# The first tile's diagonals built on chip, idle products for TensorE, fewer scatters, and five low parts at other slots

## The chip, the cores and the metric

The kernel runs on all 8 cores of one Trainium2 chip. Each core has its own input of 1024 tokens by 128 channels and runs the same program; no data passes between cores. The metric is the device time in microseconds of the slowest core. In three runs the kernel before took 221.6, 222.93 and 222.95 us, median 222.93.

Names of engines: TensorE (PE in the profile; PEld is its weight load), VectorE (DVE), ScalarE (ACT), GpSimd (POOL) and SyncE (SP), which here only issues transfers.

## The reference, cut to what matters

The input is 8 sequences of 1024 tokens, 128 channels. One sequence goes to one core.

```python
x = x + attn(_layernorm(x), ...)
x = x + ffn(_layernorm(x), ...)

# attn, b = 8, l = 1024, 8 heads of 16 channels, 33 strides from -16 to 16
wp = silu(x @ w_wave + b_wave).reshape(b, l, 3, H)
freq  = sigmoid(wp[:, :, 0]) * 15 + 1       # averaged over heads
phase = tanh(wp[:, :, 1]) * 16
decay = sigmoid(wp[:, :, 2]) * 9.5 + 0.5
q = silu(x @ w_query + b_query).reshape(b, l, H, POS)
sample_pos = centers + stride_grid * freq_avg + phase_avg
idx = clip(int(sample_pos), 0, l - 1);  values = x[idx]
rel = abs(stride_grid) * freq_avg
scores = einsum(q, key_weight) * rel * SCALE
env = exp(-rel / clip(decay_avg, 0.1))
attn = softmax(where(mask, scores, -inf)) * env * mask
attn = attn / (attn.sum(-1) + 1e-8)
out = einsum(values, attn)
se = sigmoid(silu(out @ w_se1 + b_se1) @ w_se2 + b_se2)
return silu((out * se) @ w_out)

# ffn: a shared expert and 8 experts (128 -> 512 -> 128), the two best gated
```

## The kernel before, in words

**Attention without a gather.** For 64 tokens at a time (a window, `j`, 16 in all) the kernel computes the weight with which each of a span of source rows enters each of the 64 tokens and 8 heads. A window's source rows are cut into chunks of 128; a chunk of a window is a *slot*, and there are 72 (3, 4, 4, 5, 5, ... per window, so window 3 begins at slot 11, window 4 at slot 16). For each slot TensorE multiplies `features` (128 rows by 128 source columns) with a `diagonal` (128 rows by 1024, as two products of 512 columns, L844), ScalarE takes the exponential into `weight_slots` (L628), and TensorE multiplies the result with the rows (L864). Exponents are issued in groups of four slots, each ahead of the products of the group before. `features` has a top half, made by VectorE (`top_features`, L1222), and a bottom half, made by ScalarE (`bottom_features`, L638). Both read `away`, which VectorE makes for a token tile of 128 (two windows) in a round of ten pieces (`stage_of`, L1182 to L1213).

**The diagonal** holds, for each of the 64 tokens of a window, 8 values at its own place and zeros elsewhere, in a high and a low part. The values (`parts`) come from `slopes` (L1110 to L1118). They are written into zeroed DRAM by four small scatters a tile (`spread`, L380) and read back with 512 KB per window (`load_diagonal`, L428) into one of three buffers (`ND`). The zeros are written into DRAM by four transfers (L401, L405) from two zeroed buffers.

**The start.** `project` on TensorE (L779 to L794) turns x and projects it for the wave parameters; two idle products on `ident` (L769) come first. VectorE computes `geometry` from them. The normalized rows are turned (L763), multiplied with the query weights (L806), and the keys are summed (L813), once for each half of the tokens. In between, the high and low parts of weights are made: ScalarE copies a weight to its high part (`weights_high`, L576), TensorE computes the low part in a bank and ScalarE copies it (`weights_low_first`). Seven weights are done so (`EARLY`); the next three get their high part on ScalarE and their low part on VectorE (L1258) after windows 1 to 4 (`HIGH_AT`, `LOW_AT`), and eight more during the experts.

**Order.** `attention_plan` writes one list of steps; each engine takes its own steps from it in that order. A step `beside` a slot or `behind` a window stands in the queue of its engine right after that slot's exponential. `CHAIN` puts the steps of the first half's gate, output, second norm and routing (`post`) at slots 33 to 69. SP has one queue: moved rows (L419, L420), scatters, loads of diagonals and of weights. The experts (L931 to L953) follow on TensorE.

Of the kernel before, what the change touches and what calls it, by code (L numbers as in the profile page):

```python
# [8 lines left out]
def build_program(nc, x, w_proj, vectors, w_se1, b_se1, w_se2, b_se2, w_out, w1, w2, gate_w, gates_dram, diag_dram, out):  # L9
# [57 lines left out]
    EARLY, LATE = 7, 8  # L67
# [6 lines left out]
    HIGH_AT = [1, 2, 3]  # L74
    LOW_AT = [2, 3, 4]
# [14 lines left out]
    WARM_UPS = 2  # L90

    ctx = ExitStack()
    with ctx:
# [19 lines left out]
        centring = sb("centring", [P, P])  # L113
        negated = sb("negated", [P, P], F32R)
# [53 lines left out]
        def terms_of(hf, a):  # L168
# [75 lines left out]
        vec_ps = ahead_ps[:, 0:NW + 2]  # L244
        key_sums = [ahead_ps[:, 64 * (i + 1):64 * (i + 1) + NTH * NH] for i in range(2)]
# [7 lines left out]
                 "cleared cleared_odd parts_ready parts_out_even parts_out_odd away_ready nearest_in nearest_ready top_ready bottom_ready "  # L253
# [128 lines left out]

        with nc.Block(no_gpsimd_drain=True) as block:

            @block.sync
            def _(sp):
# [13 lines left out]
                for r in range(2):  # L400
                    sp.dma_start(diag_dram[r], diagonal[:, 0].bitcast(F32)).then_inc(s["cleared"], 16)  # L401
                for n in range(FIRST_RAWS):
                    load_weights(n)
                for r in range(2, 4):
                    sp.dma_start(diag_dram[r], diagonal[:, ND - 1].bitcast(F32)).then_inc(s["cleared_odd"], 16)  # L405
# [580 lines left out]
            def _(dve):  # L986
# [419 lines left out]
                for i in range(PIECES):  # L1406
                    windows(0, i)
# [74 lines left out]
```

## Time and profile before

| | before |
|---|---|
| median of three runs | 222.93 us |
| the profiled execution | 222.96 us |
| its span (core 2, the slowest) | 221.3 us |
| spans of the cores | 217.2 to 221.3 us |
| TensorE busy | 203.3 us, 92% |
| VectorE busy | 161.2 us, 73% |
| ScalarE busy | 156.8 us, 71% |
| POOL busy | 55.9 us, 25% |
| DMA | 22.03 MB, mean 100 GB/s |

The span runs from the first to the last instruction of a core. Busy time of TensorE is modelled from pipelined products, so 92% is not 92% of its peak. In the rows further down, L844 is line 844 of the kernel; an engine's idle time stands in square brackets with what ended it; PEclk is the granted clock as a share of 2.4 GHz. A helper has one line for all its calls: L571 is every plain copy of ScalarE, L763 every group of four turned blocks.

### The profile page before, as it was taken

To read this page: it belongs to the slowest core of one execution; us is meant where nothing else is said; L and a number is where in the kernel's file an instruction comes from. 1 tells how busy PE (TensorE), PEld (TensorE's weight loads), DVE (VectorE), ACT (ScalarE), POOL (GpSimd) and SP (SyncE) were. 2 spreads that over 40 slices of the span, in tenths; PEclk is the share of its full clock that TensorE was granted. 3 is DMA by queue.
4 is the path that set the end of the run, shared out by engine and by line. 5 is a ranking of instruction groups with operands and counts; after the bars stand their busy time and mean duration, and the time that the engine had idled before them with its cause. 6 is when DMAs were issued, how large, how long until landed. Compare 5 with 4: busy or idle time off the path is not lost.

```text
span 221.3 us, 4879 instructions; the slowest of 8 cores (217.2 to 221.3 us)
## 1 busy us (share of the span) xinstructions
PE 203.3 (92%) x1317; PEld 149.7 (68%) x1317; DVE 161.2 (73%) x405; ACT 156.8 (71%) x291; POOL 55.9 (25%) x53
## 2 busy tenths in 40 slices
PE   6897756999999889899899999999999999999993
PEld 2874324777777446666578668888887888888882
DVE  6636888879978955877289579999888556666662
ACT  2267682699996586786697677778677777777760
POOL 4305110210220100200025266456122203333332
PEclk9999996599999999999999999989999999999999
DMA  4999633946453233230555011102110311111301
GB/s 143 268 251 207 154 105 124 264 135 184 121 172 102 95 101 95 98 96 4 193 89 198 0 49 52 41 8 47 47 50 8 91 47 52 47 47 47 96 3 47
DMA packets 15053, 22.03 MB, mean 100 GB/s; under 512 B 6146, under 2 KB 7715, under 8 KB 15027
## 3 DMA queue, kind: packets, MB, share of 16 engines
q1 hardware_dynamic: 14497, 21.45, 34.4%
q10 hardware_dynamic: 530, 0.26, 0.4%
q8 instruction: 12, 0.20, 0.4%
q14 instruction: 14, 0.11, 0.2%
HBM read 18.01 MB, written 2.79 MB: 94 GB/s over the span
## 4 chain that ended last, share of the span: by engine, by line
PE 78%; DMA 5%; DVE 5%; issue 4%; ACT 3%; SPq 3%; DVEq 0%; ACTq 0%
PE bank L844 14%; PE bank L931 8%; PE bank L947 8%; PE bank L953 8%; PE bank L952 8%; PE bank L932 7%; PE bank L933 7%; PE bank L864 7%; DMA x_in<-in_x 2%; PE bank L763 2%; DMA operands<-diagonals 2%; PE bank L794 1%; SPq L380 1%; DMA diagonals<-parts 1%; PE bank L883 1%
## 5 line engine op out<-in xcount | busy, mean ns | idle before, releaser
L1363 DVE TENSOR_TENSOR operands<-weightT,operands 128x512 fp32r<-128x512 f32 x72 | 57.2, 804 | 25.2 <-ACT operands L708 23.6
L704 ACT ACTIVATE weightT<-bank 128x512 f32<-128x512 f32 x72 | 43.4, 603 | 19.7 <-PE bank L933 18.7
L844 PE MATMUL bank<-operands 128*128 128x512 f32 x144 | 42.2, 434 | 6.0 <-DMA operands<-diagonals 4.7
L708 ACT ACTIVATE operands<-bank 128x512 fp32r<-128x512 f32 x72 | 43.2, 599 | 0.0
L551 POOL TENSOR_TENSOR acc<-acc,work 128x512 f32<-128x512 f32 x15 | 26.0, 1731 | 57.0 <-DVE work L1386 57.0
L844 PEld LDWEIGHTS bank<-operands 128*128 128x128 f32 x144 | 27.5, 204 | 17.1 <-issue 12.2
L931 PE MATMUL bank<-xT_hi,w_hi 128*128 128x512 f32 x72 | 29.6, 410 | 0.5 <-ACT operands L708 0.5
L952 PE MATMUL bank<-operands,w_hi 128*128 128x512 f32 x72 | 28.8, 401 | 0.0
L947 PE MATMUL bank<-operands,w_hi 128*128 128x512 f32 x72 | 28.8, 399 | 0.0
L953 PE MATMUL bank<-operands,w_lo 128*128 128x512 f32 x72 | 28.7, 399 | 0.0
L932 PE MATMUL bank<-xT_lo,w_hi 128*128 128x512 f32 x72 | 28.7, 399 | 0.0
L933 PE MATMUL bank<-xT_hi,w_lo 128*128 128x512 f32 x72 | 28.6, 398 | 0.0
L628 ACT ACTIVATE weightT<-bank 128x512 f32<-128x512 f32 x42 | 23.0, 593 | 5.0 <-PE bank L844 4.7
L538 POOL TENSOR_SCALAR work<-columns,token 128x640 int16<-128x640 int16 (+1 forms) x6 | 7.1, 1183 | 45.3 <-DVE work L1189 45.3
L931 PEld LDWEIGHTS bank<-xT_hi,w_hi 128*128 128x128 f32 x72 | 13.7, 190 | 5.9 <-issue 3.0
L947 PEld LDWEIGHTS bank<-operands,w_hi 128*128 128x128 f32 x72 | 13.7, 190 | 3.5 <-issue 0.3
L933 PEld LDWEIGHTS bank<-xT_hi,w_lo 128*128 128x128 f32 x72 | 13.7, 190 | 3.3
L953 PEld LDWEIGHTS bank<-operands,w_lo 128*128 128x128 f32 x72 | 13.7, 190 | 3.2
L952 PEld LDWEIGHTS bank<-operands,w_hi 128*128 128x128 f32 x72 | 13.7, 190 | 3.2
L932 PEld LDWEIGHTS bank<-xT_lo,w_hi 128*128 128x128 f32 x72 | 13.7, 191 | 2.9
L628 ACT ACTIVATE acc<-bank 128x512 f32<-128x512 f32 x20 | 11.1, 597 | 3.5 <-PE bank L844 3.3
L515 POOL TENSOR_TENSOR w_lo<-sums,w_hi 128x512 fp32r<-128x512 f32 x4 | 5.8, 1460 | 28.3 <-DVE w_hi L1392 28.3
(223 smaller groups left out, 299.0 us busy)
## 6 DMA issues: line engine op xcount, KB each, us to landing
operands<-diagonals SPq DMA_DIRECT2D x16, 512.0 KB, 4.0
work<-gates_by_expert SPq DMA_DIRECT2D x16, 256.0 KB, 3.2
stage<-in_w SPq DMA_DIRECT2D x10, 256.0 KB, 7.3
diagonals<-operands SPq DMA_DIRECT2D x4, 512.0 KB, 9.1
sums<-in_w SPq DMA_DIRECT2D x4, 256.0 KB, 3.4
moved<-in_w SPq DMA_DIRECT2D x3, 256.0 KB, 7.7
diagonals<-parts SPq DMA_DIRECT2D x32, 4.0 KB, 2.6
moved<-xn SPq DMA_DIRECT2D x1, 420.0 KB
```

Of the source, the lines that this page charges most:

```text
L551: G.tensor_tensor(acc[:, half], acc[:, half], scaled[:, m % 2], ALU.add).then_inc(s["summed"], 1)
L628: nc.scalar.activation(weight_slots[n % len(weight_slots)], turn[n % NX][:], ACT.Exp).then_inc(s["weights_ready"], 1)
L704: nc.scalar.activation(hid[:, n % NHID], ups[n % len(ups)][:], ACT.Silu)
L708: nc.scalar.activation(hid_hi[:, m % 2, k], ups[n % len(ups)][:], ACT.Silu).then_inc(s["hidden_hi"], 1)
L844: ins = nc.tensor.matmul(turn[n % NX][:], features[:, j % NF, cols], diagonal[:, j % ND, a * NH * HB:(a + 1) * NH * HB], start=a == 0, sto ...
L931: nc.tensor.matmul(ps, w_hi[:, e, units], xT_hi[:, half], start=True, stop=False)
L932: nc.tensor.matmul(ps, w_hi[:, e, units], xT_lo[:, half], start=False, stop=False)
L933: nc.tensor.matmul(ps, w_lo[:, e, units], xT_hi[:, half], start=False, stop=True).then_inc(s["up_done"], 1)
L947: nc.tensor.matmul(ps, w_hi[:, g, units], hi, start=k == 0, stop=False)
L952: nc.tensor.matmul(ps, w_hi[:, g, units], lo, start=False, stop=False)
L953: nc.tensor.matmul(ps, w_lo[:, g, units], hi, start=False, stop=k == NHC - 1).then_inc(s["down_done"], 1)
L1363: V.tensor_tensor(hid_lo[:, m % 2, k], hid[:, n % NHID], hid_hi[:, m % 2, k].bitcast(F32), ALU.subtract).then_inc(s["hidden_lo"], 1)
```

## The change

- The diagonals of the first token tile (windows 0 and 1) are not scattered and loaded but built. `twice` and `fold` are made from `ident`. TensorE multiplies `twice` with the first tile's parts (`spread_parts`), so that each of the 128 rows has the values of its token; VectorE selects the rows' own parts (`select_parts`), then VectorE builds the two halves of window 0's diagonal, and POOL the two of window 1's (`build_diagonal`: `fold` times `selected`, 128x512 each).
- `features` always has the top half in the first 64 rows and the bottom half in the others; diagonals in DRAM are laid out to match, and a tile is scattered with two transfers in place of four.
- One zeroed buffer in place of two; all four clears read it. SP scatters the second tile first, and the moved rows come after the third tile's scatter.
- Idle products: six on the zeroed buffer before `ident` is there, four ahead of the first turned rows, two ahead of the first queries and two ahead of the key sums (before: two on `ident`).
- The first queries come ahead of the first low part on TensorE, and ahead of the second high part on ScalarE. The test of which samples lie inside, for the first tile, comes after the first slopes.
- `EARLY` is 5 in place of 7, `HIGH_AT` is [3, 5, 8, 9, 10] and `LOW_AT` [4, 6, 9, 10, 11].

```diff
     USE = [a * (NE + 1) + e for e in [NE] + list(range(NE)) for a in range(2)]
 
 
-    EARLY, LATE = 7, 8
+    EARLY, LATE = 5, 8
     NSTAGED = NG - LATE
     FIRST_RAWS = 5
 
 
     LATE_HIGH_AT = [1 + 3 * n for n in range(LATE)]
 
-    HIGH_AT = [1, 2, 3]
-    LOW_AT = [2, 3, 4]
+    HIGH_AT = [3, 5, 8, 9, 10]
+    LOW_AT = [4, 6, 9, 10, 11]
 
     QUERY_AT = {4: "keys", 5: "slopes", 12: "small weights", 14: "ends"}
 
...
         def columns_of(t):
             return slice(0, P * max(window(2 * t)[3], window(2 * t + 1)[3]))
 
+        def loads_up_to(j):
+
+            return j // ND + (j % ND >= 2)
+
+        def build_diagonal(eng, b, a):
+
+            to = diagonal[:, b, a * NH * HB:(a + 1) * NH * HB].rearrange("p (l h) -> p l h", h=NH)
+            return eng.tensor_tensor(to, fold[:].unsqueeze(2).broadcast_to([P, HB, NH]),
+                                     selected[:, b, a].unsqueeze(1).broadcast_to([P, HB, NH]), ALU.mult)
+
         def raw_arrived(eng, n):
             eng.wait_ge(raw_loaded[n], 16)
 
         def spread(eng, t):
 
             for b in range(2):
-                for f in range(2):
-                    row = (2 * (t % 2) + b) * P + (b ^ f) * HB
-                    to = bass.AP(tensor=diag_dram.tensor, offset=row * 2 * NH * HB,
-                                 ap=[[2 * NH * HB + NH, HB], [NH * HB, 2], [1, NH]])
-                    eng.dma_start(to, parts[b * HB:(b + 1) * HB, t, :, f, :].bitcast(F32)
-                                  ).then_inc(parts_out[t % 2], 16)
+                to = bass.AP(tensor=diag_dram.tensor, offset=(2 * (t % 2) + b) * 2 * P * NH * HB,
+                             ap=[[NH * HB + NH, HB], [HB * NH * HB, 4], [1, NH]])
+                eng.dma_start(to, parts[b * HB:(b + 1) * HB, t].rearrange("p a f h -> p (a f) h").bitcast(F32)
+                              ).then_inc(parts_out[t % 2], 16)
 
         with nc.Block(no_gpsimd_drain=True) as block:
 
...
                 def load_diagonal(j):
 
                     t = j // 2
-                    sp.wait_ge(parts_out[t % 2], 64 * (t // 2 + 1))
+                    sp.wait_ge(parts_out[t % 2], 32 * ((t + 1) // 2))
                     if j >= ND:
                         sp.wait_ge(s["exponents"], SLOTS_BEFORE[j - ND + 1])
-                    sp.dma_start(diagonal[:, j % ND].bitcast(F32), diag_dram[2 * (t % 2) + j % 2]
+                    src = bass.AP(tensor=diag_dram.tensor, offset=(2 * (t % 2) + j % 2) * 2 * P * NH * HB,
+                                  ap=[[NH * HB, P], [P * NH * HB, 2], [1, NH * HB]])
+                    sp.dma_start(diagonal[:, j % ND].rearrange("p (a n) -> p a n", a=2).bitcast(F32), src
                                  ).then_inc(diag_loaded[j % ND], 16)
 
-                move_rows()
-                sp.wait_ge(s["cleared"], 32)
+                sp.wait_ge(s["cleared"], 64)
                 sp.wait_ge(s["parts_ready"], 1)
-                spread(sp, 0)
-                load_diagonal(0)
-                load_diagonal(1)
-                sp.wait_ge(s["cleared_odd"], 32)
                 spread(sp, 1)
-                for j in range(2, NJ):
-                    if j % 2 and (j + 1) // 2 < NT:
-                        t = (j + 1) // 2
-                        if t == NTH:
+                for t in range(1, NT):
+                    load_diagonal(2 * t)
+                    if t + 1 < NT:
+                        if t + 1 == NTH:
                             sp.wait_ge(s["parts_ready"], 2)
-                        for used in (2 * t - 4, 2 * t - 3):
-                            sp.wait_ge(diag_loaded[used % ND], 16 * (used // ND + 1))
-                        spread(sp, t)
-                    load_diagonal(j)
-                    if j == 2:
+                        if t > 1:
+                            for used in (2 * t - 2, 2 * t - 1):
+                                sp.wait_ge(diag_loaded[used % ND], 16 * loads_up_to(used))
+                        spread(sp, t + 1)
+                    if t == 1:
+                        move_rows()
+                    load_diagonal(2 * t + 1)
+                    if t == 1:
                         for n in range(NRAW, NSTAGED):
                             load_weights(n)
 
...
                 for i in range(2):
                     reciprocal_root(slice(i * NTH, (i + 1) * NTH), (s["var_ready"], i + 1), "rstd_ready")
                 sampled(slice(2, NT))
+                pool.wait_ge(s["parts_selected"], 1)
+                build_diagonal(G, 1, 0)
+                build_diagonal(G, 1, 1).then_inc(s["built_second"], 1)
                 for what, n in plan:
                     if what == "weights low" and n >= NSTAGED:
                         weights_low(n)
...
                 act.dma_start(vec_row[:], vectors.rearrange("(a n) -> a n", a=1)).then_inc(s["row_loaded"], 16)
                 act.wait_ge(s["setup_consts"], 1)
                 nc.scalar.activation(gap[:], minus_half[:, 0:NTH], ACT.Tanh)
+                for f in range(2):
+                    ins = copy(twice[:, :, f], ident[:].rearrange("p (b q) -> p b q", b=2))
+                ins.then_inc(s["twice_ready"], 1)
                 turned()
                 normalize(0)
                 waves()
                 turned_rows(0)
                 weights_high(0)
                 wave_parameters()
+                queries(0)
                 weights_high(1)
-                queries(0)
                 weights_low_first(0)
                 weights_high(2)
                 normalize(1)
                 weights_low_first(1)
+                weights_low_first(2)
                 turned_rows(1)
                 weights_high(3)
-                weights_low_first(2)
                 queries(1)
+                weights_low_first(3)
                 for n in range(4, EARLY):
                     weights_high(n)
-                    weights_low_first(n - 1)
-                weights_low_first(EARLY - 1)
+                    weights_low_first(n)
                 for j in range(2):
                     bottom_features(j)
                 for what, n in plan:
...
                 def warm_up(n, ps):
 
                     for _ in range(n):
-                        nc.tensor.matmul(ps[:], ident[:], ident[:].unsqueeze(1).broadcast_to([P, 4, P]), start=True, stop=True)
+                        nc.tensor.matmul(ps[:], diagonal[:, ND - 1, 0:P], diagonal[:, ND - 1, 0:NH * HB], start=True, stop=True)
 
                 def project():
 
+                    pe.wait_ge(s["zeroed"], 1)
+                    warm_up(WARM_FIRST, turn[3])
                     pe.wait_ge(s["ident_ready"], 1)
-                    warm_up(WARM_UPS, turn[3])
                     pe.wait_ge(x_loaded[0], 16)
                     turn_four(lambda t: x_in[:, t, :], turn[0], "x_turned")
                     pe.wait_ge(s["centring_ready"], 1)
...
                                                start=True, stop=True)
                     ins.then_inc(s["key_summed"], 1)
 
+                def spread_parts():
+
+                    pe.wait_ge(s["twice_ready"], 1)
+                    pe.wait_ge(s["parts_ready"], 1)
+                    for b in range(2):
+                        ins = nc.tensor.matmul(first_parts[:, b], twice[:, b].rearrange("p f q -> p (f q)"),
+                                               parts[:, 0].bitcast(F32), start=True, stop=True)
+                    ins.then_inc(s["parts_spread"], 1)
+
                 def weights_low_first(n):
 
                     raw_arrived(pe, n)
...
                                      ).then_inc(s["down_done"], 1)
 
                 project()
+                warm_up(WARM_ROWS, low_ps[1])
                 turn_rows(0)
+                warm_up(WARM_SHORT, low_ps[1])
+                queries(0)
                 weights_low_first(0)
-                queries(0)
+                warm_up(WARM_SHORT, low_ps[1])
+                sum_keys(0)
                 weights_low_first(1)
-                sum_keys(0)
+                spread_parts()
                 weights_low_first(2)
                 turn_rows(1)
                 weights_low_first(3)
...
                             dve.wait_ge(s["bottom_ready"], 2 * t - 2)
                         V.tensor_tensor(away[:, t % 2, w], apart[:, w], size[:, w], ALU.max).then_inc(s["away_ready"], 1)
 
+                def select_parts():
+
+                    dve.wait_ge(s["parts_spread"], 1)
+                    for f in range(2):
+                        rows = slice(f * HB, (f + 1) * HB)
+                        ins = V.tensor_copy(selected[rows], first_parts[rows, :, :, f])
+                    ins.then_inc(s["parts_selected"], 1)
+
                 def top_features(j):
 
                     w, own = slice(0, window(j)[3] * P), slice(j % 2 * HB, (j % 2 + 1) * HB)
...
                 keyed(0)
                 samples(slice(0, 2))
                 slopes(0)
+                inside(slice(0, 2))
                 extremes(slice(0, 2))
                 for i in range(PIECES):
                     windows(0, i)
+                    if ROUND[i] == "stride":
+                        select_parts()
+                    elif ROUND[i] == "place":
+                        dve.wait_ge(s["parts_selected"], 1)
+                        build_diagonal(V, 0, 0)
+                    elif ROUND[i] == "half steps":
+                        build_diagonal(V, 0, 1).then_inc(s["built_first"], 1)
                 for j in range(2):
                     top_features(j)
                 keyed(1)
```

## Rows read from the trace of the kernel before

**Rows 1.** Cores: span and mean granted clock.

```profile
core 2: 221.3 us, clock 0.970
```

**Rows 2.** Chain of waits, core 2, 14 to 46 us: start, length, what.

```profile
30.76 4.48 DMA operands<-diagonals
...
35.38 4.61 PE bank L844 x10
```

**Rows 3.** Windows, core 2: busy us by engine, granted clock (PEclk), DMA share, GB/s.

```profile
6.30:13.40 7.10, 7.10 (x33) 6.85 (x34) 3.52 (x24) 2.81 (x7) 2.02 (x2) 1.00 0.98 225
...
34.80:44.50 9.70, 9.12 (x32) 7.14 (x36) 7.87 (x30) 5.17 (x9) 1.36 (x1) 0.50 0.59 164
```

**Rows 4.** Timeline of TensorE, core 2: start, us, line, names, count, idle before.

```profile
9.99 3.45 PE L794 MATMUL bank<-centred_w,acc 128*128 128x24 f32 x16
...
16.53 1.51 PE L806 MATMUL bank<-weightT,proj_w 128*128 128x512 f32 x2
...
51.72 2.11 PE L844 MATMUL bank<-operands 128*128 128x512 f32 x8
...
107.38 0.47 PE L931 MATMUL bank<-xT_hi,w_hi 128*128 128x512 f32 x1
```

**Rows 5.** Waits of TensorE, core 2, 50 to 107 us: total, times, longest.

```profile
PE bank L883 <- DVE mix L1292: 1.1, 1, 1.1
PE bank L844 <- ACT weightT L628: 0.9, 2, 0.5
PE bank L763 <- DVE stage L1008: 0.8, 1, 0.8
PE bank L864 <- ACT weightT L628: 0.7, 1, 0.7
PE bank L844 <- ACT acc L628: 0.4, 1, 0.4
```

**Rows 6.** Timeline of VectorE, core 2.

```profile
16.27 0.35 DVE L1088 TENSOR_REDUCE wave_sum<-mix 128x24 f32<-128x192 f32 x1 [0.98 <-ACT mix L600]
...
19.56 0.69 DVE L1072 SCALAR_TENSOR_TENSOR x<-weightT,x 128x512 f32<-128x512 f32 x1 [1.25 <-ACT x L621]
...
28.95 0.43 DVE L1213 TENSOR_TENSOR work<-work 128x512 bf16<-128x512 uint16 x1
...
45.03 0.49 DVE L1213 TENSOR_TENSOR work<-work 128x640 bf16<-128x640 uint16 x1
...
46.90 0.54 DVE L1222 TENSOR_SCALAR operands<-work,token 64x640 fp32r<-64x640 bf16 x1
...
74.47 0.69 DVE L1292 TENSOR_TENSOR mix<-mix,bank 128x512 f32<-128x512 f32 x1
```

**Rows 7.** Chain of waits, core 2, 48 to 52 us.

```profile
50.73 1.06 PE bank L864 x32
```

**Rows 8.** Timeline of VectorE and of POOL, core 2, in the experts.

```profile
116.10 0.68 DVE L1363 TENSOR_TENSOR operands<-weightT,operands 128x512 fp32r<-128x512 f32 x1
117.00 1.48 DVE L1363 TENSOR_TENSOR operands<-weightT,operands 128x512 fp32r<-128x512 f32 x1 [0.23 <-ACT operands L708]
...
116.32 1.61 POOL L515 TENSOR_TENSOR w_lo<-sums,w_hi 128x512 fp32r<-128x512 f32 x1 [1.63 <-DVE w_hi L1392]
```

**Rows 9.** Timelines of TensorE and VectorE, core 0.

```profile
8.15 2.04 PE L794 MATMUL bank<-centred_w,acc 128*128 128x24 f32 x16
11.48 1.09 PE L763 MATMUL bank<-ident,xn 128*128 128x128 f32 x4 [1.29 <-ACT xn L607]
...
14.50 1.91 PE L806 MATMUL bank<-weightT,proj_w 128*128 128x512 f32 x2
...
49.77 2.11 PE L844 MATMUL bank<-operands 128*128 128x512 f32 x8
...
42.97 0.49 DVE L1213 TENSOR_TENSOR work<-work 128x640 bf16<-128x640 uint16 x1
```

**Rows 10.** Timeline of ScalarE, core 2.

```profile
94.02 0.60 ACT L571 ACTIVATE xT_hi<-bank 128x512 fp32r<-128x512 f32 x1 [1.61 <-PE bank L763]
```

More of the change, by code:

```diff
@@ L88, in build_program @@
     PIECES = 10
-    WARM_UPS = 2
+    WARM_FIRST, WARM_ROWS, WARM_SHORT = 6, 4, 2
     ctx = ExitStack()
@@ L113, in build_program @@
         centring = sb("centring", [P, P])
+        twice = sb("twice", [P, 2, 2, HB])
+        fold = sb("fold", [P, HB])
+        selected = sb("selected", [P, 2, 2, NH])
         negated = sb("negated", [P, P], F32R)
@@ L399, in _ @@
                 sp.wait_ge(s["zeroed"], 1)
-                for r in range(2):
-                    sp.dma_start(diag_dram[r], diagonal[:, 0].bitcast(F32)).then_inc(s["cleared"], 16)
+                for r in (2, 3):
+                    sp.dma_start(diag_dram[r], diagonal[:, ND - 1].bitcast(F32)).then_inc(s["cleared"], 16)
                 for n in range(FIRST_RAWS):
                     load_weights(n)
-                for r in range(2, 4):
-                    sp.dma_start(diag_dram[r], diagonal[:, ND - 1].bitcast(F32)).then_inc(s["cleared_odd"], 16)
+                for r in (0, 1):
+                    sp.dma_start(diag_dram[r], diagonal[:, ND - 1].bitcast(F32)).then_inc(s["cleared"], 16)
                 small = [(se1_w[:], w_se1), (se2_w[:], w_se2), (out_w[:], w_out), (gate_wT[:], gate_w),
@@ L631, in bottom_features @@
                 def bottom_features(j):
-                    w, own, other = (slice(0, window(j)[3] * P), slice(j % 2 * HB, (j % 2 + 1) * HB),
-                                     slice((1 - j % 2) * HB, (2 - j % 2) * HB))
+                    w, own = slice(0, window(j)[3] * P), slice(j % 2 * HB, (j % 2 + 1) * HB)
                     act.wait_ge(s["away_ready"], j // 2 + 1)
@@ L637, in bottom_features @@
                         act.wait_ge(s["exponents"], SLOTS_BEFORE[j - NF + 1])
-                    nc.scalar.activation(features[other, j % NF, w], away[own, j // 2 % 2, w], ACT.Identity,
+                    nc.scalar.activation(features[HB:P, j % NF, w], away[own, j // 2 % 2, w], ACT.Identity,
                                          bias=less_kmin[own, j // 2:j // 2 + 1]).then_inc(s["bottom_ready"], 1)
@@ L1010, in zeros @@
                 def zeros():
-                    for zero in (diagonal[:, 0], diagonal[:, ND - 1]):
-                        ins = V.memset(zero.bitcast(F32), 0.0)
-                    ins.then_inc(s["zeroed"], 1)
+                    V.memset(diagonal[:, ND - 1].bitcast(F32), 0.0).then_inc(s["zeroed"], 1)
                     V.memset(ones[:], 1.0).then_inc(s["ones_ready"], 1)
@@ L1025, in matrices @@
                     V.tensor_scalar(negated[:], ident[:], -1.0, None, ALU.mult).then_inc(s["negated_ready"], 1)
+                    seq(V.tensor_tensor(fold[:], ident[:, 0:HB], ident[:, HB:P], ALU.add))
                 def first_norm():
@@ L1128, in samples, with inside @@
                     step_of(V.tensor_tensor(at, at, over(centers[:, tiles], of), ALU.add))
-                    step_of(V.tensor_tensor(at, at, over(phase[:, tiles], of), ALU.add))
+                    seq(V.tensor_tensor(at, at, over(phase[:, tiles], of), ALU.add))
+                def inside(tiles):
+                    at, ok = pos[:, tiles], valid[:, tiles]
+                    seq.wait()
                     step_of(V.tensor_scalar(ok, at, 0.0, None, ALU.is_ge))
@@ L1221, in top_features @@
                         dve.wait_ge(s["exponents"], SLOTS_BEFORE[j - NF + 1])
-                    V.tensor_scalar(features[own, j % NF, w], away[own, j // 2 % 2, w], kmax[own, j // 2:j // 2 + 1], 0.0,
+                    V.tensor_scalar(features[0:HB, j % NF, w], away[own, j // 2 % 2, w], kmax[own, j // 2:j // 2 + 1], 0.0,
                                     ALU.subtract, ALU.min).then_inc(s["top_ready"], 1)
```

10 lines of the change are left out of this document (8 added, 2 removed).

## The prediction, made before the result was known

> **What bounds the kernel now.** I read the core table first. The slowest core is core 2, 221.3 us [rows 1]; its execution took 222.96 us, so 1.7 us lie outside the span, and the median shown is 222.93: for this purpose the same number. Then the chain of waits. Up to 28 us it runs through ACT and SP, then through the scatter of the first tile and the load of the first diagonal (4.5 us), and only then does TensorE begin the exponents, at 35.38 [rows 2]. The granted clock shows the second half of that cost: after 4.7 us without work TensorE is at 0.50, which is 1.2 GHz, and stays there to about 44.6 [rows 3], so ten exponent products take 0.46 us each. The timeline gives the marks: the exponents of slot 16 begin at 51.72 and the experts at 107.38 [rows 4]. From slot 16 on, attention took 55.7 us, of which TensorE waited 3.9 in five places [rows 5]; core 0 has the same five waits, and the same length between slot 16 (49.77 [rows 9]) and its experts. The experts' 111 us are TensorE's own, and the change touches nothing there. So the change is worth what it moves slot 16, less what it adds to those five places.
>
> **What decides slot 16.** Slot 16 is the first of window 4, which needs the features of the third token tile. VectorE finishes `away` of that tile at 45.5 and the top half at 47.44 [rows 6]. ScalarE's bottom half is queued ahead of the exponential of slot 11, and the product of slot 11 is queued ahead of slot 16 on TensorE. The first route needs 1.92 from `away` (to 47.44), the second a bottom half (0.75), an exponential (0.6 [rows 10]), a product (0.3) and the signals between them: 2.05 for both. Before, TensorE came 4 us later than that, so VectorE was hidden. That cover is what the change uses up.
>
> **Part 1: the diagonals on chip.** The wait for the load goes (4.7 us idle, and a start at 1.2 GHz). What is late next is VectorE, which made its first `away` at 29.4 [rows 6] and now does more before it:
> - Two selects of 64x32 from PSUM, each below the 0.35 of VectorE's reduction of 192 columns [rows 6] and above nothing: 0.15 each by their width, 0.3 together (0 to 0.7).
> - Two builds of 128x512 from two operands in SBUF, start to start 0.6 to 0.7 (the like subtraction takes 0.68 [rows 8]): 1.3.
> - Two builds on POOL, 1.3 to 1.75 each by the like POOL subtraction, lie beside exactly these VectorE operations. The low part of hidden units, 0.68 alone, takes 1.48 beside a POOL subtraction of 1.61 [rows 8]: VectorE loses 0.8. I take 0.7 for each build, since operands and size agree but some operations beside them are single-operand ones: 1.4, between 0 (no collision) and 3.2 (both POOL operations whole). The Trainium skill's page "SBUF — State Buffer" says the port pair shared by the two engines is an exclusive lock, the loser blocking fully; by that rule the loss could be 3.2 in place of 1.4, and the sum 1.8 more.
> - The one memset fewer (0.9) falls in VectorE's slack before x arrives: nothing. `fold`, `inside` (a move of 0.6) and two ScalarE copies of `ident` before 7 us: nothing. `spread_parts` on TensorE: four passes of little width, 0.6, ready before the select asks. But the low part of weight 2, the second turned rows and the second queries are queued behind it; they have 3 us of slack, since the two low parts fewer (EARLY 7 to 5) give ScalarE four operations of 0.6 [rows 10] back before its first bottom half.
>
> **Part 2: the idle products and the new order.** On core 2 the projection ran at little over half the pace of core 0 (16 small products 3.45 us [rows 4], against 2.04 there [rows 9]; the granted clock is recorded as 1.00 [rows 3], so only the durations tell) and ended at 13.4. Four idle products at 0.46 now stand before the turned rows: 1.8 later. ScalarE's copy of them stands ahead of the wave parameters, so VectorE's geometry starts at about 17.9 and not at 16.27 [rows 6], and its 2.05 us end at 20.0. The queries move ahead of the first low part, which pays most back: ready at 18.2 against 18.04. VectorE's key products start at 20.0 and not at 19.56: 0.4 later. The six first idle products end near 5.0 (2.3 plus 6 times 0.46), and x comes on core 2 at 6.1, so TensorE is idle ahead of it. On core 0 it is the other way round: TensorE waited 1.3 for the normalized rows [rows 9], the idle products fit in there, and queries begin near 12.9 in place of 14.50.
>
> **Sum to slot 16, core 2.** VectorE later by 0.4 + 0.3 + 1.3 + 1.4 = 3.4. `away` of tile 2: 45.5 + 3.4 = 48.9, plus 2.05 gives 51.0, against 51.72: **0.7 earlier**. TensorE by itself could be there at 46 (start at 33.7 when the first features are done, 16 exponents of 0.51 [rows 4], 12 products of 0.265 [rows 7], key sums 0.9), so nearly all of the 4.7 us comes back as a wait for VectorE.
>
> **Part 3: the low parts.** Five, not three, and at slots 20 to 55. Those taken away at slots 10, 15 and 20 lay under TensorE, which did not wait there: no gain. The new ones:
> - Slot 30, before the denominators. VectorE runs nearly without a pause from there to the product at 74.47 [rows 6], for which TensorE then waits 1.1 [rows 5]: +0.6.
> - Slot 45, the high copy on ScalarE (0.5 start to start), ahead of the exponential for which TensorE waits 0.4: +0.5. Its low part on VectorE falls into an idle stretch before the gate.
> - Slot 50, VectorE, between the variances and the second normalization, for which TensorE waits 0.8: +0.6.
> - Slot 55, VectorE; the copy of xT_hi, which began at 94.02 right after its product [rows 10], must now wait for the last of the five: +0.45, with one of TensorE's waits for the exponentials (0.5) right behind.
> Together **+2.15**, from 1.0 if later waits swallow half to 2.6 if each costs its full mean.
>
> **Part 4: transfers.** Half as many scatters on SP, 512 KB loads cut into twice as many runs of 2 KB, and the moved rows (4 issues of 0.8 to 1.0) behind the second scatter. The diagonal of window 3 is asked for at about 35 and lands at 39.7, wanted at 42: cover of 2 us. The moved rows are wanted in the fifties. Nothing; if a load took 2 us longer it would show at slot 11, still ahead of VectorE's limit.
>
> Total: 222.96 - 0.7 + 2.15 = **224.4 us**.
>
> **Rivals.**
> (B) Every core projects at core 0's pace [rows 9]. There the queries end near 13.8 in place of 16.41 [rows 9], so the slopes come some 2.5 earlier; `inside` returns 0.6. VectorE is later by 3.0 - 1.95 = 1.05: `away` 43.5 + 1.05, slot 16 at 46.6, on a core with x 0.7 later 47.3. 222.96 - 4.4 + 2.15 = 220.7. For it: half the cores did this before. Against: the slowest core decides, and the idle products now end before x.
> (C) Slower. While TensorE waits for VectorE between slots 11 and 16 (46 to 51) it is idle as long as it was before 35.38, and its clock falls, now where it bounds. A stretch like core 2's 9.8 us at half pace costs up to 4.9, a third of it 1.7: 226 to 229, middle 227. [...] Against: the exponents of slots 12 to 15 and three products run within that stretch, so it is less empty than the 4.7 us before.
> (E) VectorE keeps up and the clock stays high, slot 16 at 46.0: 219.4. The Trainium skill's page "TensorE: Matmul & The Clock Gate", section "HAM oscillation — how this bites in real kernels", tells of waits for transfers that send the array back to half clock; by that rule removing the wait brings 5.7 at once. The trace agrees on the fall [rows 3]; what speaks against the gain is the time of `away` [rows 6].
> (D) The late low parts hide, or the change as a whole exchanges one wait for an equal one: 222.3.
>
> **Chances.** Forecast 0.40 (its own range 223.0 to 226.0), B 0.25, E 0.10, D 0.10, C 0.15. A change of 1% is about what the measurement can tell from none: 220.7 and 225.2. Faster: E and half of B, 0.25. Slower: C and a fifth of the forecast, 0.23. The rest, 0.52, within. The range goes from E to the near half of C: 219.0 to 226.6.
>
> **What would show it.** First exponent near 33.7 with no wait on a transfer; a new TensorE wait near slot 11 or 16 for an operation of VectorE or ScalarE; slot 16 near 51 on the slowest core, and below 48 on those that projected at core 0's pace; slot 16 to experts 57.8 in place of 55.7, with three of the waits [rows 5] grown by 0.6, 0.5 and 0.6. The prediction is wrong if slot 16 comes below 48 everywhere (B or E), or if a clock of 0.50 stands beyond slot 16 (C).

## The result, and the profile after

The changed kernel takes 228.82 us (median of 10 runs; before, beside it, 222.94): 1.028 times as long, 95% interval 1.025 to 1.031. It is slower; the forecast was 224.4, and 228.8 lies outside the range of 219.0 to 226.6. The profiled execution took 228.12 us. Its cores, the slowest and the fastest:

```profile
core 1: 220.4 us, clock 0.961
...
core 3: 226.6 us, clock 0.965
```

Against core 2 of before [rows 1] the slowest core is 5.3 us longer. Three marks on TensorE split this: the exponents of slot 16; the first product of the first half's chain, which waits for the mix (L915, before L883); and the first product of the experts.

| slowest core, us | slot 16 at | slot 16 to mix | mix to experts | experts and end |
|---|---|---|---|---|
| before, core 2 | 51.7 | 23.59 | 32.07 | 113.9 |
| after, core 3 | 53.5 | 25.04 | 34.68 | 113.4 |
| difference | +1.8 | +1.45 | +2.6 | -0.5 |

Before, the two middle numbers are the same on all eight cores within 0.06 us. The chain of waits of core 3 (start, length, what) shows what stands ahead of slot 16:

```profile
47.33 0.50 DVE work L1244
...
49.95 0.73 DVE sums L1289
...
50.77 0.74 DVE sums L1291
...
51.59 0.04 ACT sums L665
...
52.16 0.59 ACT acc L643
...
52.88 0.44 PE bank L896 x8
...
53.47 2.09 PE bank L876 x8
```

No transfer stands in it: VectorE, then ScalarE. `away` of tile 2 is done at 50.0, and slot 16 comes 3.4 behind it, not 2.05, because the exponential of the boundary terms (L665) stands ahead of the exponential of slot 11 on ScalarE and waits for two operations that VectorE makes after `away` (L1289, L1291). The waits of TensorE from 50 us on, same core (total, times, longest), answer to [rows 5]. The first stands ahead of the product of slot 11, and so ahead of slot 16; the others stand behind it:

```profile
PE bank L896 <- ACT acc L643: 2.3, 1, 2.3
PE bank L915 <- DVE mix L1340: 2.1, 1, 2.1
PE bank L896 <- ACT weightT L643: 1.2, 2, 0.7
PE bank L876 <- ACT weightT L643: 1.1, 1, 1.1
PE bank L876 <- ACT acc L643: 0.9, 1, 0.9
PE bank L780 <- DVE stage L1044: 0.9, 1, 0.9
```

Before there was no wait like the first in this stretch, and the other five rows were 1.1, 0.7, 0.9, 0.4 and 0.8: 2.3 us more. The windows of 52 to 56 and 79 to 83 us show the rest (the columns are those of [rows 3]; core 3, then core 5, whose slot 16 came at 51.5):

```profile
52.00:56.00 4.00, 2.96 (x35) 2.12 (x39) 3.73 (x12) 3.95 (x10) 0.88 (x1) 1.00 0.28 84
79.00:83.00 4.00, 4.00 (x10) 2.43 (x8) 2.88 (x8) 3.10 (x6) 0.00 (x0) 0.57 0.05 4
```

```profile
52.00:56.00 4.00, 4.00 (x39) 2.73 (x37) 3.35 (x12) 3.95 (x8) 0.00 (x0) 0.57 0.00 0
79.00:83.00 4.00, 3.56 (x42) 2.15 (x40) 3.13 (x7) 3.82 (x7) 0.00 (x0) 1.00 0.49 134
```

A granted clock of 0.50 is 1.2 GHz; 0.57 is a window of which the greater part ran at 1.2 GHz. Seven of eight cores have such a stretch behind slot 16: cores 0, 2 and 5 near 52 us, cores 3, 4 and 7 near 80, core 6 at both places, core 1 nowhere. Before, no core had any there. Core 3 falls after its 2.1 us wait for the mix, core 5 after 3.5 us of waiting ahead of the product of slot 11. A wait of 2.1 us for the mix stands on all eight cores, and only on four of them is it followed by a fall; what decides this is open. The eight exponent products of slots 16 to 19 on core 5 take 3.3 us at the low clock in place of 2.1.

### The profile page after: what moved, and what is told of

It is laid out like the page before. It is cut to its first block, busy times and chain, and to the rows that moved or that the text cites. A ratio compares the mean times of both kernels' runs of the same rounds, so it can differ in the third digit from the quotient of the medians.

```text
span 226.6 us, 4878 instructions; the slowest of 8 cores (220.4 to 226.6 us)
## 1 busy us (share of the span) xinstructions
PE 204.3 (90%) x1325; PEld 151.2 (67%) x1325; DVE 165.1 (73%) x411; ACT 156.7 (69%) x291; POOL 59.7 (26%) x55
## 4 chain that ended last, share of the span: by engine, by line
PE 72%; DVE 13%; issue 7%; ACT 3%; DMA 3%; DVEq 1%; ACTq 0%
PE bank L876 11%; PE bank L963 8%; PE bank L979 7%; PE bank L985 7%; PE bank L984 7%; PE bank L965 7%; PE bank L964 7%; PE bank L896 6%; DMA x_in<-in_x 3%; PE bank L780 2%; PE bank L812 1%; DVE work L1237 1%; PE bank L915 1%; DVE operands L1270 1%; PE bank L919 1%
## 5 line engine op out<-in xcount | busy, mean ns | idle before, releaser
L1411 DVE TENSOR_TENSOR operands<-weightT,operands 128x512 fp32r<-128x512 f32 x72 | 57.8, 812 | 25.2 <-ACT operands L722 23.8
L876 PE MATMUL bank<-operands 128*128 128x512 f32 x144 | 41.4, 428 | 3.9 <-ACT operands L652 1.8
L563 POOL TENSOR_TENSOR acc<-acc,work 128x512 f32<-128x512 f32 x15 | 27.0, 1800 | 55.0 <-DVE work L1434 54.9
L876 PEld LDWEIGHTS bank<-operands 128*128 128x128 f32 x144 | 26.8, 200 | 15.3 <-issue 10.6
L984 PE MATMUL bank<-operands,w_hi 128*128 128x512 f32 x72 | 28.7, 399 | 0.0
L652 ACT ACTIVATE operands<-work,less_kmin 64x640 fp32r<-64x640 bf16 (+2 forms) x16 | 12.4, 776 | 3.8 <-DVE work L1253 3.1
```

Source lines behind the costliest of these rows:

```text
L563: G.tensor_tensor(acc[:, half], acc[:, half], scaled[:, m % 2], ALU.add).then_inc(s["summed"], 1)
L876: ins = nc.tensor.matmul(turn[n % NX][:], features[:, j % NF, cols], diagonal[:, j % ND, a * NH * HB:(a + 1) * NH * HB], start=a == 0, sto ...
L984: nc.tensor.matmul(ps, w_hi[:, g, units], lo, start=False, stop=False)
L1411: V.tensor_tensor(hid_lo[:, m % 2, k], hid[:, n % NHID], hid_hi[:, m % 2, k].bitcast(F32), ALU.subtract).then_inc(s["hidden_lo"], 1)
```

## The experiments

Ratios are to the kernel before on the same chip, run beside each kernel. Its own median lay between 221.9 and 223.1 us there, so kernels are compared by the ratio and not by the microseconds. "Mix" and "experts" stand for the two middle columns above, on the slowest core of the profiled run.

| kernel | us | ratio (95%) | slot 16 | mix | experts |
|---|---|---|---|---|---|
| after | 228.82 | 1.028 (1.025 to 1.031) | 53.5 | 25.0 | 34.7 |
| lows_undone | 225.76 | 1.017 (1.014 to 1.021) | 53.3 | 25.0 | 32.9 |
| lows_alone | 225.69 | 1.015 (1.010 to 1.021) | 50.8 | 25.1 | 34.7 |
| lows_sooner | 223.11 | 1.005 (1.002 to 1.008) | 50.2 | 25.5 | 32.9 |
| term_later | 227.70 | 1.026 (1.023 to 1.029) | 52.6 | 26.1 | 34.7 |
| fill_wait | 228.75 | 1.032 (1.029 to 1.035) | 53.6 | 25.2 | 34.7 |
| no_pool_build | 226.97 | 1.019 (1.013 to 1.026) | 52.6 | 25.0 | 34.7 |
| no_row_fill | 227.02 | 1.018 (1.011 to 1.024) | 52.8 | 26.2 | 34.7 |
| warm_nine | 227.73 | 1.025 (1.019 to 1.031) | 52.7 | 26.2 | 33.8 |
| x_first | 227.64 | 1.021 (1.016 to 1.026) | 52.4 | 26.3 | 34.7 |
| act_build | 228.15 | 1.025 (1.018 to 1.032) | 54.5 | 24.7 | 33.8 |
| fill_before | 222.42 | 1.002 (0.999 to 1.006) | 52.4 | 23.6 | 32.1 |
| before_x_first | 222.55 | 1.002 (0.999 to 1.005) | 52.6 | 23.6 | 32.1 |
| fill_x_first | 222.43 | 1.002 (0.998 to 1.005) | 52.0 | 23.6 | 32.1 |
| combined | 223.26 | 1.006 (1.003 to 1.009) | 50.8 | 25.0 | 32.9 |

**The low parts: undone, alone, and sooner.** On the changed kernel, and the other way round on the kernel before:

```diff
-    EARLY, LATE = 5, 8
+    EARLY, LATE = 7, 8
...
-    HIGH_AT = [3, 5, 8, 9, 10]
-    LOW_AT = [4, 6, 9, 10, 11]
+    HIGH_AT = [1, 2, 3]
+    LOW_AT = [2, 3, 4]
```

> The changed kernel with EARLY 7, HIGH_AT [1, 2, 3] and LOW_AT [2, 3, 4] as before; all else of the change stays. Theory A (the late low parts are the larger part of the loss): slot 16 stays near 53.5 on the slowest core, slot 16 to the experts falls from 59.7 to about 56.5, near 225.6 us. Rival B (the low parts cost the forecast 2.15, and the rest of the +4.1 behind slot 16 is the half clock that follows the waits ahead of slot 16): about 57.6 from slot 16 to the experts, near 226.7. Rival C (they are hidden, the loss behind slot 16 is something else): 228.8.

> The kernel before with EARLY 5, HIGH_AT [3, 5, 8, 9, 10] and LOW_AT [4, 6, 9, 10, 11] and nothing else of the change. Slot 16 stays at 51.7 on the slowest core. Theory A: 222.9 + 3.2 = 226.1 us, with waits of TensorE for the mix (2.1), for exponentials (0.9 and 1.1) and for the experts' xT as in the changed kernel. Rival B: 225.1. Rival C: 222.9.

Alone on the kernel before they cost 3.4 us (1.5%). The one core without a low clock behind slot 16 (core 2) needs 58.83 from there to the experts, against 55.66: 3.17 for the low parts, and 0.9 more on the seven cores that fall to 1.2 GHz near 76 us. The waits of TensorE there, core 7, 50 to 108 us, have the sizes of the changed kernel:

```profile
PE bank L883 <- DVE mix L1292: 2.1, 1, 2.1
PE bank L844 <- ACT weightT L628: 1.1, 1, 1.1
PE bank L844 <- ACT acc L628: 0.9, 1, 0.9
```

The waits are those of theory A, and its 3.2 us (a ratio of 1.014) lie within the interval; the 2.15 of rival B (1.010) lie at its edge. Slot 16 came at 50.8 and not at 51.7. Undone in the changed kernel they return 1.8 behind the mix (34.7 to 32.9) and nothing ahead of it: 25.0 stays. Five low parts, but right behind windows 1 to 6:

```diff
-    EARLY, LATE = 7, 8
+    EARLY, LATE = 5, 8
...
-    HIGH_AT = [1, 2, 3]
-    LOW_AT = [2, 3, 4]
+    HIGH_AT = [1, 2, 3, 4, 5]
+    LOW_AT = [2, 3, 4, 5, 6]
```

> The kernel before with five low parts within attention as in the change (EARLY 5), but each right behind the next window (HIGH_AT [1, 2, 3, 4, 5], LOW_AT [2, 3, 4, 5, 6]) and not spread to slot 55. Theory A (the price of low parts is their place behind slot 30, where VectorE and ScalarE release TensorE five times): two of the five stand behind slot 20, slot 16 to the experts about 56.5, near 223 us. Rival B (their number counts, as VectorE and ScalarE are full from slot 16 to the denominators anyway): 58.8 to 59.7 as with the spread ones, 225.5 us.

1.005 in time: theory A, though slot 16 to the experts is 56.8 to 58.4 and not 56.5. Behind the mix nothing but the low clock (0.9) is left, ahead of it 1.1 to 1.9 come on top. So 2.2 of the 3.4 us are the place of the low parts; the 1.2 that stay are not separated into place and count.

**The exponential ahead of slot 11.**

```diff
-    SUM_STEPS = (("term", 1, 7), ("term exp", 2, 9), ...
+    SUM_STEPS = (("term", 1, 7), ("term exp", 3, 9), ...
```

> The changed kernel with the exponential of the boundary terms of half 0 on ScalarE behind window 3 in place of window 2, so that it no longer stands ahead of the exponential of slot 11. Theory A (this exponential, which waits for VectorE's terms, sets the product of slot 11 and slot 16): slot 16 comes 1.3 earlier, about 52.1, and 227.5 us. Rival B (the top half of window 4's features and ScalarE's other work set slot 16 anyway): no change, 228.8.

Slot 16 now comes 2.4 behind `away` of tile 2 (50.2 and 52.6 on core 7) in place of 3.4: 1.0 of the missed 1.35 is shown to come from this exponential, 0.35 stays open. But slot 16 to mix grows from 25.0 to 26.1 there, with the clock at 1.00, and the time falls by some 0.5 us alone, which the two intervals do not tell from nothing. What is moved off slot 16 is met again at the mix.

**Idle products in the wait ahead of slot 11.**

```diff
+                def fill(n):
+
+                    for _ in range(n):
+                        nc.tensor.matmul(mixed[1][:, 256:256 + NP], ident[:], proj_w[:], start=True, stop=True)
...
+                        if n == 11:
+                            fill(9)
                         product(n)
```

> The changed kernel with nine idle products (128x152, float32, 0.25 us each by their columns) ahead of the product of slot 11, where TensorE waited 2.3 to 3.5 us, on columns that nothing reads. Theory A (the wait ahead of slot 11 drops the clock to half from slot 16 on, on cores 0, 2 and 5): the stretch at 0.50 at 52 to 56 us is gone there, slot 16 to the experts is about 1.0 shorter on these cores (59.0), slot 16 itself stays within 0.3; on cores whose stretch comes at 80 nothing changes, so between 227.8 and 228.8 in time. Rival B (the clock plays no part): 60.0 on these cores still, 228.8.

The stretch at 52 to 56 us is gone on every core. Seven of the eight then fell at 74 to 80, and need 59.5 to 59.8 in all, as core 3 did unfilled; core 3 of this run, whose slot 16 the idle products had moved to 54.9 (5.1 behind `away` of tile 2 in place of 3.4), did not fall behind slot 16 and needed 58.5. Core 5, same windows as above:

```profile
52.00:56.00 4.00, 4.00 (x39) 3.02 (x41) 3.79 (x12) 3.97 (x9) 0.88 (x1) 1.00 0.34 104
79.00:83.00 4.00, 4.00 (x9) 2.34 (x8) 2.87 (x7) 2.64 (x6) 0.00 (x0) 0.57 0.01 4
```

So the clock takes part: in the changed kernel a stretch at 52 costs 1.1 us and one near 80 costs 0.9. But after the filling the fall came at the later place, and the time did not gain (1.032 against 1.028). Where VectorE comes last at the mix anyway, the first kind costs nothing: in lows_undone core 1 has a stretch at 52 and core 0 none, and they need 57.1 and 57.0.

**POOL's two builds left out** (window 1's diagonal is zeros here).

```diff
-                build_diagonal(G, 1, 0)
-                build_diagonal(G, 1, 1).then_inc(s["built_second"], 1)
+                G.memset(selected[:, 1, 0, 0:1], 0.0).then_inc(s["built_second"], 1)
...
+                    V.memset(diagonal[:, 1].bitcast(F32), 0.0)
```

> The changed kernel without POOL's two builds; window 1's diagonal is zeros from an added early memset, so its output is not the reference's. Theory A (POOL's builds slow VectorE beside them by 1.4): the first away 1.4 earlier, slot 16 too, so slot 16 near 52.1 on the slowest cores, 227.4 us. Rival B (no collision worth counting): away and time as in the changed kernel, 228.8. Rival C (an exclusive lock, both builds whole): 2.3 earlier, 226.5.

Core 5 of the changed kernel and core 7 of this one keep step within 0.02 us up to L1229. VectorE there, first with POOL's builds, then without:

```profile
26.22 0.29 DVE L1229 TENSOR_SCALAR work<-work 128x512 bf16<-128x512 int16 x1
26.62 1.10 DVE L1233 TENSOR_SCALAR work<-work,token 128x512 f32<-128x512 bf16 x1
27.65 1.55 DVE L381 TENSOR_TENSOR operands<-fold,selected 128x512 fp32r<-128x512 f32 x1
29.12 0.28 DVE L1240 TENSOR_SCALAR work<-work 128x512 uint16<-128x512 uint16 x1
```

```profile
26.20 0.29 DVE L1229 TENSOR_SCALAR work<-work 128x512 bf16<-128x512 int16 x1
26.61 0.55 DVE L1233 TENSOR_SCALAR work<-work,token 128x512 f32<-128x512 bf16 x1
27.07 0.69 DVE L381 TENSOR_TENSOR operands<-fold,selected 128x512 fp32r<-128x512 f32 x1
27.67 0.29 DVE L1240 TENSOR_SCALAR work<-work 128x512 uint16<-128x512 uint16 x1
```

From L1229 to L1240 it is 2.90 against 1.47: the collision is 1.4 us, and `away` (31.7 to 30.3) and slot 16 (51.5 to 50.2) of this pair of cores follow (theory A). The ratio falls from 1.028 to 1.019; the intervals just overlap. If VectorE had been blocked for both builds whole, 2.3 would have come back (rival C); 1.4 did. The Trainium skill's page "SBUF — State Buffer" has an exclusive lock, held for the whole of one instruction, between VectorE operations with two inputs in SBUF and POOL operations that read it. The trace agrees for VectorE's two-operand build: POOL's second build ended at 28.64, and VectorE's, begun at 27.65, ended 0.56 later, near its own 0.69.

**ScalarE builds in POOL's place.**

```diff
-                build_diagonal(G, 1, 0)
-                build_diagonal(G, 1, 1).then_inc(s["built_second"], 1)
...
+                for a in range(2):
+                    to = diagonal[:, 1, a * NH * HB:(a + 1) * NH * HB].rearrange("p (l h) -> p l h", h=NH)
+                    for h in range(NH):
+                        ins = nc.scalar.activation(to[:, :, h], fold[:], ACT.Identity, scale=selected[:, 1, a, h:h + 1])
```

> The changed kernel with window 1's two builds on ScalarE (16 activations of 128x64 with a scale of its own for each head, 0.2 to 0.3 us each) in place of POOL's two. Theory A: VectorE loses no time to POOL, away 1.4 earlier, and ScalarE's 3 to 4.5 us lie in its idle stretch at 25 to 30 us: slot 16 near 52.1, 227.4 us. Rival B (ScalarE becomes the bound of the first features): first exponent 2 to 3 later, slot 16 the same or later, 228.8 to 230.

`away` came earlier (27.5 on the cores that project at the fast pace, 28.9 in the changed kernel), but the first exponent at 40.7 on the slowest cores, and slot 16 at 54.5: the path of rival B. Its time of 228.8 to 230 was not reached, and the ratio of 1.025 is not outside the interval of the changed kernel.

**Idle products, fewer and more.**

```diff
-    WARM_FIRST, WARM_ROWS, WARM_SHORT = 6, 4, 2
+    WARM_FIRST, WARM_ROWS, WARM_SHORT = 6, 0, 0      (no_row_fill)
+    WARM_FIRST, WARM_ROWS, WARM_SHORT = 9, 4, 2      (warm_nine)
```

> The changed kernel without the idle products ahead of the first turned rows (4), the queries (2) and the key sums (2). Theory A (they stand in the chain of the wave parameters): turned rows, wave parameters and VectorE's geometry 1.8 to 2.0 earlier on cores that project at the slow pace, away and slot 16 1.5 to 2 earlier, 227.0 us. Rival B (without them TensorE's clock falls earlier and eats it): slot 16 within 0.5 of the changed kernel's, 228.5.

Core 6 here and core 5 of the changed kernel both have x at 5.1 and the slow pace. The first geometry operation of VectorE (with, then without the idle products):

```profile
16.47 0.35 DVE L1123 TENSOR_REDUCE wave_sum<-mix 128x24 f32<-128x192 f32 x1 [2.55 <-ACT mix L615]
```

```profile
14.90 0.35 DVE L1123 TENSOR_REDUCE wave_sum<-mix 128x24 f32<-128x192 f32 x1 [0.99 <-ACT mix L615]
```

The four idle products cost 1.57 on the path (theory A), `away` comes 1.6 earlier (30.2 against 31.7), the time falls by 1%. Part of it goes to a low clock near slot 16 again (slot 16 to mix 26.0 to 27.0 on six cores), which is what rival B had right.

> The changed kernel with nine first idle products in place of six, so that TensorE is busy up to 6.8 us, where x came on the slow cores. Theory A (TensorE's pause ahead of x makes the projection slow, 3.45 for the 16 wave products in place of 2.04): all cores at 2.04 to 2.5, away 1.4 earlier on the slowest, slot 16 near 52, 227.4 us. Rival B (the pace comes from elsewhere): 3.45 on most cores, and those with x at 5.1 now start up to 1.6 later, 228.8 to 229.5.

Five of the eight cores now project at 2.04 to 2.5 (before 4, after 1), and the sixteen wave products of the worst core still take 3.45 with x at 7.0. That the three more products did this is not shown: in fill_wait, whose start is that of the changed kernel, four of eight cores are as fast, and in lows_undone three. The change in time (1.025 against 1.028) is not outside the intervals either, so theory A stays open.

**x ahead of the clears.** On the changed kernel, on the kernel before, and there with three idle products ahead of the first exponent:

```diff
                 sp.wait_ge(s["zeroed"], 1)
+                sp.wait_ge(x_loaded[0], 16)
```

```diff
                 for n in range(4, EARLY):
                     weights_low_first(n)
+                warm_up(3, turn[2])
                 for what, n in plan:
```

> The changed kernel with SP's first two clears (and all transfers behind them) waiting until the first half of x has landed. Theory A (the clears, issued 1 us sooner since there is one memset less, hold up x on some cores): x is turned at 5.1 to 5.3 on every core, the slowest cores' slot 16 comes 1.5 to 2 earlier, 227.0 us. Rival B (x is late because all eight cores load at once): x as in the changed kernel, and weights a little later, 228.8 to 229.5.

> The kernel before with SP's clears (and the weights behind them) waiting until the first half of x has landed. In the profiled run of before, x was turned at 5.2 to 6.3. Theory A (the clears share the transfers with x, and the slowest core is one whose x came late): x at 5.1 to 6.2, the slowest core's slot 16 up to 0.8 earlier, 222.0 against 222.9 at best, ratio 0.995 to 1.0. Rival B (the weights, now up to 2 us later, become what the first low parts wait for): the first exponent 1 later, ratio 1.003.

x was turned at 5.1 to 6.3 in these two, against 5.1 to 7.4 and 5.2 to 6.3. On the kernel before nothing changes in time. On the changed kernel the ratio falls from 1.028 to 1.021; the intervals overlap. Slot 16 of the slowest core came at 52.4 in place of 53.5, so late x may cost the changed kernel about a microsecond there, but how much of the late x is the change's and how much chance stays open: fill_before, which starts its clears as late as before, had one core at 7.9.

> The kernel before with three idle products on ident (128x512, float32, 0.85 us each at the full clock) ahead of its first exponent, in the wait for the first diagonal. Theory A (the half clock at 34 to 44 us is what made slot 16 late, and VectorE stands 2.8 us behind that): the clock is 1.00 from the first exponent on, slot 16 at away of tile 2 plus 3.4, so 46.9 to 48.9, and 220.1 us, or 221.2 if a half-clock stretch of 1.1 us follows later. Rival B (the clock's low stretch only moves behind the first exponent): slot 16 and time as before, 222.9.

> The kernel before with both: clears that wait for x and three idle products (128x512, float32) ahead of the first exponent. Theory A (with the clock at 1.00 the slowest core is the one whose x came last, 7.9 in the profiled run of the idle products alone): slowest slot 16 near 50 in place of 52.4, 55.66 to the experts, span 218.6 to 219.5, ratio 0.99. Rival B (the loads of the later diagonals, for which TensorE waited 3.6 to 4.8 us in that run, set slot 16): slot 16 near 51.5 on the slowest core, ratio 1.0.

In the run of the idle products alone every core starts its exponents at 1.00, and five of eight keep it to 46 us; on cores 2, 3 and 5 it falls to 0.50 within 6 us of the first exponent, as rival B has it. The window of core 4 (the slowest), and the waits of core 0:

```profile
34.00:46.00 12.00, 9.60 (x67) 6.11 (x66) 9.86 (x35) 8.38 (x15) 1.86 (x2) 1.00 0.63 197
```

```profile
PE bank L844 <- DMA operands<-diagonals: 4.8, 3, 2.0
```

Started at full clock, TensorE runs into the loads. Cores 0 and 2 wait for those of windows 0, 2 and 3 (4.8 and 3.8 us in all), core 4 for those of windows 0 and 2 (2.4), where core 2 of before waited for window 0 alone (4.7). Slot 16 stays at 51.6 to 52.4 on these three slowest cores, while cores 1 and 7, at 1.00 all along, have it at 47.5 and 48.2, as theory A said. x came to core 4 late (7.9), and on core 0 the clock fell behind the last wait for a load, so neither is a clean test. The run with x ahead of the clears has one: its slowest core, core 6, had x at 6.1 and a clock of 1.00 from 34 to 52 us, and slot 16 still came at 52.0, behind 3.9 us of waits for loads. Both intervals hold 1.0, and rival B of fill_x_first stands.

**Combined**: the changed kernel with the old low parts, WARM_FIRST 7 and no further idle products, and clears behind x.

> The changed kernel with the old low parts (EARLY 7, HIGH_AT [1, 2, 3], LOW_AT [2, 3, 4]), no idle products behind the projection, seven first ones, and clears that wait for x. By the single runs: slot 16 near 51.2 on the slowest core, 57 to 58 from there to the experts, 223.0 us. Theory A (the prices add): 222.5 to 224. Rival B (what is taken from the front returns as further stretches at half clock): 225.

1.006: the best form of the change, theory A, and by its interval (1.003 to 1.009) still slower than the kernel before. On six of its cores slot 16 to mix is 24.7 to 25.0; on cores 3 and 6, where `away` of tile 2 was done 4.6 and 5.4 ahead of slot 16 and not 3.2 to 3.6 as on the others, it is 23.6, as before. No version of the change that was run is as fast as the kernel before.

## Why the prediction was wrong, point by point

The forecast for the span was 222.7, the measured one 226.6: 3.9 apart.

- **What is late next.** Right: the wait for the first load went, and VectorE's `away` of tile 2 set slot 16. First exponent on the slowest core 37.2, not 33.7: TensorE also waited 2.0 for ScalarE's high copy of the fifth weight. On core 3 that is not on the path, since TensorE waited again, 2.3, ahead of the product of slot 11.
- **VectorE later by 3.4.** At equal x and pace it holds: `away` at 28.7 (core 1 of before, x at 5.46) against 31.7 (core 5 of after, x at 5.10), 3.4 with the 0.4 of x. Inside, the terms differ: collision 1.4 as taken; own selects and builds 1.2 (forecast 1.6); the four idle products 1.57, of which the other changes of order return 0.8, so 0.75 net where 0.4 stood. On the slowest core x came 0.6 later as well, which the sum did not have: `away` of tile 2 at 50.0, not 48.9.
- **`away` plus 2.05.** The step that failed first. Before, TensorE came last and hid what follows `away`. The sum counted the bottom half and one exponential on ScalarE, and left out the exponential of the terms queued between them, which waits for VectorE. 3.4 measured: 1.4 of the 3.9, of which term_later gives back 1.0. With x and the order, slot 16 was 1.8 later than before and not 0.7 earlier.
- **The low parts, 2.15.** The second step that failed, in size. 3.17 by themselves. Behind the mix the forecast was 1.55, measured 1.7 to 1.8, but its closeness is in part luck. The waits of slots 45 and 55, forecast +0.5 and +0.45, grew by 0.5 and 0.6 (core 1 of after, which has no low clock, against before). But the wait for the second normalization, forecast +0.6, grew by 0.1, and a wait of 0.5 for an exponential at 88.3 us, which was not forecast, is new. Ahead of the mix one low part of 0.6 was counted, and 1.45 measured. The one behind slot 30 (67.89 us on core 3) takes 1.21 and not 0.68, beside a POOL operation. The one behind slot 20 does too (59.62), but it did so in the kernel before (56.95 on core 2), so it is no part of the difference. And the 1.45 has a second cause: with the old low parts the changed kernel has it too (25.0), since VectorE itself comes to slot 16 with less lead. Either brings it; both together bring no more.
- **The clock behind slot 16.** Rival C had the mechanism: waits for VectorE, then 1.2 GHz where TensorE bounds. It was given 0.15 and stood outside the sum. It is 0.9 of the 3.9 on core 3, and 1.1 more on core 5. On three cores its place was near 80 us alone, where the longer wait for the mix stands, and not right behind slot 16. That the measured time lies in the 226 to 229 of this rival is luck: the clock was to cost 1.7 to 4.9 us on top of the forecast, and it cost 0.9; the rest came from the two steps above. The Trainium skill's page "TensorE: Matmul & The Clock Gate", section "HAM oscillation — how this bites in real kernels", describes the fall behind waits for transfers; here waits for VectorE and ScalarE did the same.
- **The experts** and the end took 0.5 less on the slowest core, which was not forecast. It is no effect of the change that can be shown: this stretch took 112.9 to 113.9 on the eight cores of before and 112.8 to 113.4 on those of after.
- 2.5 (slot 16), 0.9 (ahead of the mix: 1.45 for 0.6), 1.0 (behind it: 2.6 for 1.55, of which 0.9 is the clock) and -0.5 (the experts and the end) make the 3.9.
- **Transfers: nothing.** Right for diagonals and moved rows: no wait of TensorE in the changed kernel is for them. For the clears and x it stays open (above).
- **What bounded the kernel before.** I put the late slot 16 down to the wait for the first load and to the half clock behind it. The slowest cores of fill_before and fill_x_first kept 1.00 up to slot 16 and had it at 52.4 and 52.0: further loads of diagonals stand right behind the first.

## What to carry to other kernels

When the engine that came last is freed, count everything that is queued between the next engine's result and the mark, on every engine, with what each of these waits for; a cover of 3 us hid a 1.4 us step here. Work that is spread into the gaps of an engine costs by its place: the same five low parts cost 3.4 us at slots 20 to 55 and 1.2 behind windows 2 to 6. A wait that grows from 1 to 2 us can be paid twice, once as the wait and once as the clock behind it, and idle products in one wait may be followed by the fall at the next.

## What the hardware showed that was not expected

- The low stretches add up: from slot 16 to the experts the changed kernel takes 58.9 us with none (core 1), 59.6 to 60.0 with one (six cores) and 60.8 with two (core 6).
- VectorE beside POOL: the one-operand operation of 128x512 (L1233) took 1.10 in place of 0.55 and the two-operand build (L381) 1.55 in place of 0.69, while POOL's two builds ran for 2.3 us. So 0.9 of POOL's time cost VectorE nothing.
- Sixteen small products take from 2.04 to 3.45 us, mostly the one or the other, at a recorded clock of 1.00 both times, and what a core gets differs from core to core and run to run, even with x at the same 5.1 us (2.05 on core 1 of after, 3.45 on core 5). The cause is open.
